# Moving the layer normalisations of a fused RWKV, attention and expert kernel from VectorE to GpSimd

**Profiler page.** The page is one execution under the profiler, slowest core; times in us unless marked ns, Lnnn a source line. Parts: engine busy times, 40 slices in busy tenths (PEclk is TensorE's granted clock), DMA queues, the critical chain, the costliest instruction groups (busy, mean ns, idle before and its releaser), DMA issues. The chain is left out here.

```text
span 1837.3 us, 19644 instructions
## 1 busy us (share of the span) xinstructions
PE 1269.7 (69%) x6976; PEld 844.3 (46%) x6976; DVE 1209.3 (66%) x3077; ACT 817.5 (44%) x1290; POOL 149.4 (8%) x185
## 2 busy tenths in 40 slices
PE   1766677789266667688836676769864666776986
PEld 1434356455144445655514444565542344465553
DVE  6888753565688865356568886535666888644565
ACT  2554444534255544544335554445424445444542
POOL 2000010010100001000000000000010000100001
PEclk8877787989588778789958787779886788877998
DMA  4000000000000000000000000000000000000000
GB/s 171 1 0 1 6 18 1 1 1 1 24 1 1 0 6 18 1 1 1 1 24 1 1 0 17 7 1 1 1 5 21 1 1 0 23 1 1 1 1 12
DMA packets 14828, 17.13 MB, mean 9 GB/s; under 512 B 2158, under 2 KB 11516, under 8 KB 14588
## 3 DMA queue, kind: packets, MB, share of 16 engines
q1 hardware_dynamic: 13852, 10.40, 1.9%
q10 hardware_dynamic: 864, 5.31, 0.8%
HBM read 13.61 MB, written 2.10 MB: 9 GB/s over the span
## 5 line engine op out<-in xcount | busy, mean ns | idle before, releaser
L400 PE MATMUL ps<-CONST,xn 128*128 128x128 f32 x320 | 82.1, 414 | 280.1 <-DVE xn L847 179.9
L410 PE MATMUL ps<-mk,W 128*128 128x512 f32 x320 | 193.2, 742 | 59.1 <-DVE mk L862 59.1
L400 PEld LDWEIGHTS ps<-CONST,xn 128*128 128x128 f32 x320 | 53.9, 206 | 299.8 <-DVE xn L847 183.9
L369 POOL TENSOR_TENSOR rstd<-veps,HALF 128x4 f32<-128x4 f32 x96 | 99.1, 1032 | 1125.8 <-DVE veps L839 961.3
L642 ACT ACTIVATE hp<-ps,VECS 128x512 f32<-128x512 f32 x64 | 49.8, 778 | 270.5 <-PE ps L400 270.5
L987 DVE TENSOR_REDUCE smax<-ps 128x16 f32<-128x2048 f32 x32 | 73.2, 2287 | 105.7 <-PE ps L466 105.7
L405 PE MATMUL ps<-W,kf 128*128 128x128 f32 x1024 | 127.4, 278 | 16.9 <-ACT kf L652 16.9
L410 PEld LDWEIGHTS ps<-mk,W 128*128 128x128 f32 x320 | 71.2, 236 | 146.9 <-issue 135.7
L410 PE MATMUL ps<-mr,WE 128*128 128x512 f32 x256 | 131.7, 640 | 0.0
L405 PEld LDWEIGHTS ps<-W,kf 128*128 128x128 f32 x1024 | 119.0, 192 | 23.1 <-ACT kf L652 23.1
L847 DVE TENSOR_SCALAR xn<-x,mvar,rstd 128x128 f32<-128x128 f32 x320 | 89.2, 361 | 29.0 <-POOL rstd L369 26.9
(11 more groups left out here) (179 smaller groups left out, 2676.7 us busy)
## 6 DMA issues: line engine op xcount, KB each, us to landing
W<-wl ACTq DMA_DIRECT2D x4, 832.0 KB, 7.5
x<-xs SPq DMA_DIRECT2D x10, 256.0 KB, 3.2
ctxs<-ctxT SPq DMA_DIRECT2D x8, 256.0 KB, 3.6
kf<-bias_rows SPq DMA_DIRECT2D x8, 256.0 KB, 2.8
out<-xn SPq DMA_DIRECT2D x8, 256.0 KB, 2.3
WE<-we ACTq DMA_DIRECT2D x1, 1536.0 KB, 13.7
kf<-dup SPq DMA_DIRECT2D x2, 512.0 KB
WX<-wx ACTq DMA_DIRECT2D x1, 320.0 KB, 10.2
```

The source lines that it names most:

```text
L369: nc.gpsimd.tensor_tensor(rstd[s][:, :], veps[s][:, :], HALF[:, :], ALU.pow).then_inc(sig["rstd"][s], 1)
L400: last = nc.tensor.transpose(ps[s][:, bank, b * P:(b + 1) * P], src[s][:, b, :], IDENT)
L410: return nc.tensor.matmul(ps[s][:, bank, :], w, src, start=start, stop=stop)
```

**Old kernel.**

- median of 3 runs: 1834.55 us
- the profiled execution, its span: 1837.3 us
- PE busy: 1269.7 us (69%)
- DVE busy: 1209.3 us (66%), 3077 instructions
- ACT busy: 817.5 us (44%)
- POOL busy: 149.4 us (8%), 185 instructions
- `L369 POOL rstd<-veps,HALF`, 96 times: 99.1 us, mean 1032 ns
- `L847 DVE xn<-x,mvar,rstd`, 320 times: 89.2 us, mean 361 ns

**Task.**

```python
def layernorm(x, w, b):                       # EPS = 1e-05
    m, v = mean(x), var(x)
    return (x - m) * rsqrt(v + EPS) * w + b

x = layernorm(x, ln0_w, ln0_b)
for l in range(4):                            # RWKV layers
    h = layernorm(x, ln1_w[l], ln1_b[l])      # time mix
    k, v, sr = ...                            # three 128x128 products of h mixed with its time shift
    x = x + (sr * wkv(decay[l], first[l], k, v)) @ Wo[l].T
    h = layernorm(x, ln2_w[l], ln2_b[l])      # channel mix, 128 -> 512 -> 128
    x = x + sigmoid(xr @ Wcr[l].T) * (square(relu(xk @ Wck[l].T)) @ Wcv[l].T)

x = _layernorm(x + rwkv(x));  x = _layernorm(x + cross_attention(x, ctx))   # no weights
x = _layernorm(x + experts(x))                # 2 rounds, 6 experts top-2 and 2 shared, RMS norm after each
```

**Change tried.** GpSimd now adds epsilon, negates the mean, takes the root, and does the four subtract-and-multiply instructions of a normalisation; VectorE stops after the statistics, and its signal to GpSimd leaves with the last of them. The RMS norms of the expert rounds and the first normalisation of stream inputs stay as they were. GpSimd does its normalisations in the order in which the statistics come.

```diff
+        minus = per_stream("minus", [P, ROWS])
...
+        pool_own = [ctx.enter_context(nc.semaphore(f"pool_own{s}")) for s in range(STREAMS)]
...
+                    def normed(s, dst, src):
+
+                        seen[s] += 1
+                        pool.wait_ge(sig["var"][s], seen[s])
+                        nc.gpsimd.tensor_scalar(veps[s][:, :], mvar[s][:, :, 1], EPS, 1.0, ALU.add, ALU.mult
+                                                ).then_inc(pool_own[s], 1)
+                        kept[s] += 1
+                        nc.gpsimd.tensor_scalar(minus[s][:, :], mvar[s][:, :, 0], -1.0, 0.0, ALU.mult, ALU.add)
+                        pool.wait_ge(pool_own[s], kept[s])
+                        nc.gpsimd.tensor_tensor(rstd[s][:, :], veps[s][:, :], HALF[:, :], ALU.pow).then_inc(
+                            pool_own[s], 1)
+                        kept[s] += 1
+                        pool.wait_ge(pool_own[s], kept[s])
+                        for b in range(ROWS):
+                            last = nc.gpsimd.tensor_scalar(dst[s][:, b, :], src[s][:, b, :], minus[s][:, b:b + 1],
+                                                           rstd[s][:, b:b + 1], ALU.add, ALU.mult)
+                        return last
 
-                    for s in order:
-                        root(s)
+                    for s in order[:-STREAMS]:
+                        normed(s, xn, x).then_inc(sig["xn"][s], 1)
+                    for s in both:
+                        normed(s, xa, x).then_inc(sig["xn"][s], 1)
...
                         for b in range(ROWS):
-                            n = done(s, nc.vector.bn_aggr(mvar[s][:, b, :], stats[s][:, b, :]))
-                        need(s, n)
+                            last = nc.vector.bn_aggr(mvar[s][:, b, :], stats[s][:, b, :])
+                        if not rms:
+                            last.then_inc(sig["var"][s], 1)
...
-                        else:
-                            nc.vector.tensor_scalar(veps[s][:, :], mvar[s][:, :, 1], eps, None, ALU.add).then_inc(
-                                sig["var"][s], 1)
-
-                    def normed(s, dst, src):
-
-                        norms[s] += 1
-                        dve.wait_ge(sig["rstd"][s], norms[s])
-                        for b in range(ROWS):
-                            last = nc.vector.tensor_scalar(dst[s][:, b, :], src[s][:, b, :], mvar[s][:, b, 0:1],
-                                                           rstd[s][:, b:b + 1], ALU.subtract, ALU.mult)
-                        return last
...
-                            if l:
-                                normed(s, xn, x).then_inc(sig["xn"][s], 1)
-                            else:
+                            if not l:
...
-                            normed(c, xn, x).then_inc(sig["xn"][c], 1)
...
-                    for s in both:
-                        normed(s, xa, x).then_inc(sig["xn"][s], 1)
                     for s in both:
 
                         dve.wait_ge(sig["bias_loaded"][s], 32)
...
-                    for s in both:
-                        normed(s, xn, x).then_inc(sig["xn"][s], 2)
```

More of the change, by code:

```diff
@@ L191, in network @@
         dve_own = [ctx.enter_context(nc.semaphore(f"dve_own{s}")) for s in range(STREAMS)]
-        used = [q for pair in sig.values() for q in pair] + dve_own
+        pool_own = [ctx.enter_context(nc.semaphore(f"pool_own{s}")) for s in range(STREAMS)]
+        used = [q for pair in sig.values() for q in pair] + dve_own + pool_own
         def slots():
@@ L365, in _ @@
                     seen = [0, 0]
+                    kept = [0, 0]
                     def root(s):
@@ L387, in _ @@
                                 sig["windows"][s], 1)
-                    for n in range(norms - seen[0]):
+                    for s in both:
+                        normed(s, xa, x).then_inc(sig["xn"][s], 1)
+                    for n in range(ROUNDS):
+                        for s in both:
+                            if n == 0:
+                                ahead_root(pool, s, 1)
                         for s in both:
                             root(s)
-                        if n < 2:
+                        if n == 0:
                             for s in both:
-                                ahead_root(pool, s, n + 1)
+                                ahead_root(pool, s, 2)
+                    for s in both:
+                        normed(s, xn, x).then_inc(sig["xn"][s], 2)
                 @block.tensor
@@ L816, in _ @@
                 def _(dve):
-                    norms = [0, 0]
                     halves = [0, 0]
@@ L829, in variances @@
                         for b in range(ROWS):
-                            n = done(s, nc.vector.bn_aggr(mvar[s][:, b, :], stats[s][:, b, :]))
-                        need(s, n)
+                            last = nc.vector.bn_aggr(mvar[s][:, b, :], stats[s][:, b, :])
+                        if not rms:
+                            last.then_inc(sig["var"][s], 1)
                         if rms:
+                            need(s, done(s, last))
                             n = done(s, nc.vector.tensor_tensor(msq[s][:, :], mvar[s][:, :, 0], mvar[s][:, :, 0],
@@ L1107, in _ @@
                         for s in both:
-                            norms[s] += 1
-                            dve.wait_ge(sig["rstd"][s], norms[s])
+                            dve.wait_ge(sig["rstd"][s], j + 1)
                             for b in range(ROWS):
```

**Estimate beforehand.** No engine full, time a chain: six slots +6.0, last slot -1.6, attention's entry -2.0, first boundary -0.3, attention's end +0.5, turn's end +1.6 make +4.2 us a turn, +17 in four: 1851 us, range 1815 to 1895.

**After the run.** New time over old: 1.0241, so slower.

The changed kernel takes 1879.26 us (median of 4 runs, 1877.43 to 1879.92) against 1834.1 us: the ratio is 1.0241, with a 95% interval of 1.0227 to 1.0256. The profiled executions span 1877.9 us and 1837.3 us, 40.6 us apart.

What follows compares the result with a forecast made beforehand.

Steps and rivals of the forecast that it cites:

- the main mechanism: At slot boundaries, GpSimd queues two normalisations in a row, ending 1.0 us later than before; six slots cost +6.0 us a turn.
- No engine is full: Where the change acts, time is a chain; VectorE waits for ScalarE anyway, so readiness of the first normalised tile counts.
- GpSimd queues: Slot boundary: first stream's normalisation, 3.1 us, starts only 2.7 us before the second stream's statistics are there.
- A normalisation takes 3.1 us: Slot boundaries: 0.5 + 1.0 + 1.6 us on GpSimd; two end at 626.7 instead of 625.7, +6.0 us a turn.
- The last slot gives 1.6 a turn: Before the last slot, GpSimd ends at about 673.9 where VectorE's multiplies ended at 675.5: -1.6 us.
- The attention's entry gives 2.0 a turn: At the attention's entry, 2.90 us of multiplies leave a busy VectorE: -2.0 us.
- The experts' entry costs 0.5: At the attention's end, the move was put at +0.5 us a turn.
- the turn's end 1.6 a turn: At the turn's end VectorE was through at 925.0, GpSimd, starting at 920.4, at 926.6: +1.6 us.
- the first boundary gives 0.3: The first boundary of a turn was put at -0.3 us.
- The way to a faster kernel: Multiply 0.30, small instruction 0.15, normalisation 2.5 us: no queue, -4.8 us a turn, about 1815 us; faster had chance 0.22.

**Why the prediction had the direction and the main mechanism, and too small a size.**

The forecast was 1851 us, 17 us slower, with 1815 to 1895 as range and 0.65 on slower. The kernel took 1879.26 us, 45 us slower (40.6 in the profiled spans): inside the range and mainly by the forecast mechanism, but 2.4 to 2.7 times the forecast loss. Of the 24 us by which the spans miss it, 10.7 lie at the 24 slot boundaries, 4.2 at the turns' ends, 3.5 at the experts, 3.2 at the attention and 2.8 at the first boundary of each turn.

The main cause: GpSimd does a normalisation in 3.37 us, and at a boundary with two of them the second waits for the first and then takes 3.4 us from its statistics to the transposes, where root and VectorE's multiplies took 2.5. With the multiplies alone put back on VectorE, and epsilon left on GpSimd, the kernel took 1824.1 us: the whole loss comes with the four multiplies of each normalisation and the negation that they need. While the multiplies stay on GpSimd, the small instructions count too: with epsilon and the negation back on VectorE the slot boundaries took 9.9 us less, though the kernel still took 1877.83 us. With three of the first stream's multiplies left out at the slot boundaries, the boundaries lost 18.2 of their 34.7 us: a little over half is queue, the rest the second stream's own length.

Point by point:

- *No engine is full, and what leaves VectorE at a slot boundary buys almost nothing.* Right: VectorE lost 103 us of busy time, and its wait for the transposed tile rose from 43.1 to 176.0 us.
- *GpSimd queues, as the second stream's statistics come 2.7 us after the first's and a normalisation takes longer.* Right: they came 2.6 us later, and 0.84 us of queue was seen.
- *A normalisation takes 3.1 us, two end 1.0 us later than before, six boundaries cost 6.0 us a turn.* This step failed by its size: 3.37 us and 1.45 us, 8.7 a turn. The multiply was priced at 0.40 us from the copy's 0.296; its median is 0.447 and four take 1.74. The root with its hand-over took 1.12 where 1.0 was put, and the small instructions 0.43 where 0.5 was. An error of 0.27 in the length counts twice where two queue; 0.45 of these 0.54 us show at each of the 24 boundaries, which is 10.7 us of the miss.
- *The last slot gives 1.6 a turn, since GpSimd has the tile ready sooner.* The sum came out, 1.7 (6.9 in four turns), but in part by luck. In the turn read closely, the second of four, the tile was ready 1.2 us sooner (transposes 5.70 us after the addition to x, 6.87 before), and 1.0 came from TensorE, whose granted clock in the slot's first products was 0.69 instead of 0.58. With the multiplies on VectorE and only epsilon on GpSimd, 4.7 of the 6.9 us were there as well.
- *The attention's entry gives 2.0 a turn, as multiplies leave a busy VectorE.* This step failed. The stretch gave 1.2 a turn, and not for that reason: with the multiplies back on VectorE it took 368.0 us, with them on GpSimd 368.4. VectorE's multiplies did go, but GpSimd's took 2.74 us beside VectorE's bias work, the second tile's transposes started 1.6 us later than before, and VectorE waited 3.87 us for what hangs on them. In that same turn the stretch was 1.7 us shorter because TensorE's first products behind that wait ran at 0.92 of the clock where it had been 0.50; in the third, where the kernel before had the higher clock, it was 1.2 us longer. The work was priced as time of a busy engine, while the new chain through GpSimd was left out.
- *The experts' entry costs 0.5 and the turn's end 1.6 a turn; the first boundary gives 0.3.* They cost 1.4, 2.6 and 0.4; the first and the third were put down without a sum, and the third has the wrong sign. The first two, put back alone, brought the kernel to 1864.13 us, beside 1833.35 for the kernel before. These two are places where two normalisations queue with nothing beside them to hide in, so the whole of GpSimd's length shows; at the turn's end epsilon took 0.54 us beside an addition of VectorE's.
- *The way to a faster kernel: a multiply no dearer than the copy, 0.30.* It did not happen, since a multiply took half as long again. And the price is fragile: with the mean subtracted instead of its negative added, one took 0.80 us and the kernel 1960.29 us.

Two places bear on the Trainium skill. Its page "GPSIMD Engine Reference", section "4.1 Engine selection", calls one-input elementwise work on GpSimd roughly line-rate. The trace does not agree for this instruction of 128x128: on GpSimd four in a row started 0.43 us apart (1.74 less 0.447, over three) against 0.26 on VectorE (four in 1.11 us, one 0.34). The page "SBUF — State Buffer", section "Who interferes with whom", says that a VectorE instruction with two SBUF inputs contends with a GpSimd instruction that reads SBUF, and that issue order decides which of the two blocks. The trace agrees: epsilon, issued 0.18 us after VectorE's addition of two SBUF tiles (937.93, 0.66 us long), took 0.54 us instead of 0.20 and ended 0.06 us after the addition did.

**What to carry to other kernels.**

Ask of each piece of work that is moved whether its old engine is waiting at that place: only where VectorE was busy with the other stream (the last slot) did the multiplies' move pay, 0.5 us a turn (80.0 against 82.2 us), and where it stood idle the slower engine's whole length went into the time. Where a slower engine gets two jobs in a row, its length counts twice, so a length that is 9% off (3.1 for 3.37 us) turns into a much larger share of a small difference: such a price should come from a row of the same instruction, not of a similar one. Moving only the small instruction that stood ahead of the signal (epsilon, 0.19 us) was the part worth having: 1824.1 us against 1833.35. Of this, 3.7 us at the slot boundaries are its own; in the rest TensorE's clock has a share that was not separated. And a gain of a few us in a stretch is the change's only when TensorE's granted clock is the same in both traces, which has to be looked up before the stretch is explained.

**What the runs showed of the hardware.**

- On GpSimd the same instruction with the same operands (`tensor_scalar`, 128x128 fp32, two scalars per partition) had a median of 447 ns as add and multiply and of 796 ns as subtract and multiply; over the kernel, whose only difference that was, 1876.35 against 1960.29 us.
- TensorE's clock can outweigh what a chain saves. With epsilon and the negation moved back to VectorE the slot boundaries took 9.9 us less and the experts 11.1 us more, where a stretch that ran at 1.00 of the clock ran at 0.86. With multiplies left out instead, the boundaries took 18.2 us less and the experts the same 540.3 us, so it is not the gain that moves the clock; what does is not shown. Comparing stage by stage showed the gain; the total (1877.83 against 1879.26 us) hid it.
- The clock can also pass for a gain. At the attention's entry the normalised tile came 1.6 us later than before, and the stretch was 1.7 us shorter (22.4 against 24.0), as TensorE ran there at 0.92 of the clock instead of 0.50.
